# Waiting for the preceding group's landing in two loops of indirect row transfers of a graph network layer

**Trace summary.** The page is one execution under the profiler, slowest core; times in us unless marked ns, Lnnn a source line. Parts: engine busy times, 40 slices in busy tenths (PEclk is TensorE's granted clock), DMA queues, the critical chain, the costliest instruction groups (busy, mean ns, idle before and its releaser), DMA issues. The chain is left out here.

```text
span 1261.4 us, 20279 instructions
## 1 busy us (share of the span) xinstructions
PE 1015.3 (80%) x5020; PEld 626.2 (50%) x5020; DVE 942.9 (75%) x4244; ACT 690.3 (55%) x1522; POOL 941.4 (75%) x984
## 2 busy tenths in 40 slices
PE   5789999979999999999999206888778877878781
PEld 2334444438877877877877103444334433333330
DVE  3435454546999999999999833999787777877784
ACT  2345555532677877878878642555444444444441
POOL 6667777777776777777777777777777777777777
PEclk9889999989999999999999657999798698887885
DMA  5975656343577777777777442333232232222320
GB/s 129 193 190 181 187 175 189 97 140 113 178 224 215 227 213 228 226 208 226 229 213 218 135 143 59 89 87 88 74 87 73 74 75 73 74 74 75 74 67 29
DMA packets 131958, 178.21 MB, mean 141 GB/s; under 512 B 75125, under 2 KB 76852, under 8 KB 131841
## 3 DMA queue, kind: packets, MB, share of 16 engines
q1 hardware_dynamic: 97741, 130.13, 35.3%
q0 software_dynamic: 31360, 46.18, 14.8%
q10 hardware_dynamic: 2740, 0.60, 0.3%
HBM read 101.31 MB, written 77.56 MB: 142 GB/s over the span
## 5 line engine op out<-in xcount | busy, mean ns | idle before, releaser
L355 POOL DMA_INDIRECT wide<-in_x,src_i x196 | 185.2, 945 | 74.5 <-issue 57.6
L399 POOL DMA_INDIRECT out<-wide,put_at x196 | 192.7, 983 | 60.1 <-issue 58.2
L364 POOL DMA_INDIRECT agg_d<-wide,put_at x196 | 189.1, 965 | 64.0 <-issue 57.6
L392 POOL DMA_INDIRECT node_work<-agg_d,src_i x196 | 188.1, 960 | 59.7 <-issue 57.0
L380 POOL DMA_INDIRECT wide<-agg_d,dst_at x196 | 186.1, 949 | 59.8 <-issue 52.5
L665 ACT ACTIVATE node_work<-node_work,nshift,nscale 128x96 f32<-128x96 f32 x392 | 145.6, 454 | 83.2 <-DVE nshift L933 83.1
L711 ACT ACTIVATE nT<-ps 96x512 f32<-96x512 f32 x99 | 56.9, 591 | 148.7 <-PE ps L418 148.6
L808 DVE SCALAR_TENSOR_TENSOR ps<-hidden,ps 96x512 f32<-96x512 f32 x49 | 33.9, 692 | 127.2 <-ACT hidden L644 127.2
L418 PE MATMUL ps<-ident,node_work 128*96 128x128 f32 x196 | 34.8, 306 | 110.1 <-DMA node_work<-agg_d,src_i 110.1
L896 DVE BATCH_NORM_STATS2 bn<-ps 128x6 f32<-128x96 f32 x392 | 100.0, 260 | 17.7 <-PE ps L518 17.4
L671 ACT ACTIVATE node_work<-node_work,nscale 128x96 f32<-128x96 f32 x392 | 112.7, 360 | 0.0
(11 more groups left out here) (156 smaller groups left out, 2230.5 us busy)
## 6 DMA issues: line engine op xcount, KB each, us to landing
agg_d<-zeros SPq DMA_DIRECT2D x40, 480.0 KB
x_in<-in_x SPq DMA_DIRECT2D x49, 384.0 KB, 3.0
node_work<-agg_d SPq DMA_DIRECT2D x49, 384.0 KB, 4.7
agg_d<-node_work SPq DMA_DIRECT2D x49, 384.0 KB
out<-node_work SPq DMA_DIRECT2D x49, 384.0 KB
mask<-cont_d SPq DMA_DIRECT2D x49, 208.0 KB
mask<-cont_d SPq DMA_DIRECT2D x49, 192.0 KB, 3.2
ea<-in_edge_attr SPq DMA_DIRECT2D x48, 192.0 KB
```

The costliest lines, as they stand in the source:

```text
L355: pool.indirect_dma_start(rows[:, g * EJ + j, :], None, x, rows_at(src_i, g, j)).then_inc(xs_gathered[g % 2], 16)
L364: pool.indirect_dma_start(agg_d, rows_at(put_at, g, j), rows[:, g * EJ + j, :], None).then_inc(agg_added[g % 2], 16)
L392: pool.indirect_dma_start(ahead[:, g % AHEAD, j, :], None, x1_d, rows_at(src_i, g, j)).then_inc(x1s_gathered[g % 2], 16)
L399: pool.indirect_dma_start(out, rows_at(put_at, g, j), rows[:, g * EJ + j, :], None, bounds_check=N - 1, oob_is_err=False).then_inc(out_sca ...
```

**Starting point.**

| what | value |
|---|---|
| time, median of three runs | 1264.07 us |
| the profiled execution's own time | 1263.18 us |
| its span in the trace | 1261.4 us |
| GpSimd busy | 941.4 us, 75%, x984 |
| TensorE busy, granted clock | 1015.3 us, 80%, 0.905 |
| VectorE busy, ScalarE busy | 942.9 us, 75%; 690.3 us, 55% |
| busy share of the DMA engines, 260 to 514 us | 0.63 |
| the same, 514 to 745 us | 0.68 |
| the same, 760 to 1262 us | 0.29 |

**Task.**

```python
# layer 0
src, dst = edge_index[0], edge_index[1]
edge_input = jnp.concatenate([x[src], edge_attr], axis=-1)
messages = gelu(edge_input @ mW1 + mb1) @ mW2 + mb2
gates = sigmoid(gelu(edge_input @ gW1 + gb1) @ gW2 + gb2)
aggregated = segment_sum(messages * gates, dst, num_segments=N)
update = gelu(jnp.concatenate([x, aggregated], -1) @ uW1 + ub1) @ uW2 + ub2
x = layernorm(x + layernorm(x + update) * ln_g + ln_b)
# layer 1
score = K(x)[src] * Q(x)[dst] / sqrt(D) * E(edge_attr_96)
score = exp(clip(score.sum(-1, keepdims=True), -5, 5))
wV = segment_sum(V(x)[src] * score, dst)
Z = segment_sum(score, dst)
x = layernorm(x + wV / (Z + 1e-6))
```

**Patch.** Each group of the scatter of the aggregates waits for the landing of the group just before it, where it waited for the one two before. Each group of the gather by `dst` waits for the landing of the group just before it, where it waited for the one three before. The transfers, their sizes, their order and the semaphores that they add to are as they were.

```diff
             for g in range(EGROUPS):
                 pool.wait_ge(agg_copied, g + 1)
-                if g >= 2:
-                    pool.wait_ge(agg_added[g % 2], of_group(g - 2))
+                if g >= 1:
+                    pool.wait_ge(agg_added[(g - 1) % 2], of_group(g - 1))
                 for j in range(EJ):
                     pool.indirect_dma_start(agg_d, rows_at(put_at, g, j), rows[:, g * EJ + j, :], None).then_inc(agg_added[g % 2], 16)
...
             for g in range(EGROUPS):
                 pool.wait_ge(agg_added[g % 2], of_group(g))
-                if g >= 3:
-                    pool.wait_ge(xd_gathered[g % 3], of_group(g - 3, 3))
+                if g >= 1:
+                    pool.wait_ge(xd_gathered[(g - 1) % 3], of_group(g - 1, 3))
                 for s in range(2):
                     pool.wait_ge(x1_stored[s], needs[g % NEEDS][s])
```

**Forecast.** GpSimd's row transfers were taken to bound the kernel; 48 x 2.35 (scatter) + 48 x 1.85 (gather) = 202 us, less some 10 us, on 1264 us gave 1455 us, 8 times in 10 between 1395 and 1515 us.

**Effect.** New time over old: 1.2282, so slower.

The kernel after takes 1553.82 us (median of 8 runs, 1551.81 to 1560.46) against 1265.84 us for the kernel before in the same comparison: a ratio of 1.2282, 95% interval 1.2263 to 1.2300. It is slower by 288 us; the prediction was 1455 us, in a range that ended at 1515 us. The profiled execution has a span of 1548.5 us, 287.1 us more than before.

A forecast was written before the change was run, and what follows sets the result against it.

The forecast's parts named there:

- the loss reaches the end: Next loop on GpSimd begins 1.2 us after the last gather starts, so whatever scatter and gather lose carries through.
- the node update ends as before: Node update: its stores, one in 8.6 us, are slower than a scatter group (about 7.5 us); ends near 741 us.
- a landing of 3.3 us: Scatter, sharing DMA engines with 384 KB loads and stores: 2.35 us lost at each of 48 waits.
- Its 2.5 us: Median landing taken for stores and gathers on the aggregates' tensor; would lose 1.55 us a group.
- the 89 us of the forecast: Gather by dst: 48 waits losing 1.85 us each.
- 2.8 us were taken: Gather by dst: landing assumed per group, as its later part runs after the 384 KB transfers have ended.
- 0.3 us were taken: GpSimd's issue gap, added to the landing: a group loses the landing + 0.3 - 1.25 us.
- 10 us taken back: Both loops: some 10 us less loss because fewer transfers are in flight and land sooner.
- The other side: Rival in both loops: landings within 1.25 us, hidden by the 0.3 us gap; time stays 1264 us; same 0.02.

**Why the prediction was right in its mechanism and too small in its size.**

**Main cause.** The two loops, the scatter of the aggregates and the gather by `dst`, are bounded by GpSimd, which issued a row transfer every 1.25 to 1.29 us. With a wait for the preceding group, no transfer of the next group can be issued while the last one is in flight, 48 times in each loop, and nothing hides that flight. With little other traffic, the next issue of the scatter starts about 2.95 us after the start of the last one (0.95 us of issuing, 2.0 us idle) where it was 1.26 us. The scatter grew by 153.8 us and the gather by 132.3 us, together 286 of the 287 us by which the profiled execution grew. With the scatter's wait alone the kernel took 1419.5 us, with the gather's alone 1411.4 us, against 1262.1 us without either. With both waits kept but moved behind two more transfers it took 1315.3 us: the wait itself is cheap, and what costs is the flight that nothing covers.

The Trainium skill, page "DMA: Bandwidth & Descriptors", section "Anatomy of one DMA — SWDGE (gpsimd) path", puts a transfer issued by GpSimd at about 2.0 us plus bytes / 436e3 and says that most of the 2.0 us is the receipt of the last write. For 48 KB that gives an estimate of 2.1 us; the trace agrees while little else moves (a median of 2.2 us for the scatter with the node update held back). Beside the update it is too little: no landing of the scatter is given there, but from the last issue of a group to the next group's first are 0.95 + 3.83 = 4.78 us on average, 1.8 us more than undisturbed.

**Right: the loss reaches the end.** The forecast said that whatever the two loops lose is carried on, since the next loop on GpSimd follows at once, and that the node update ends as before. Its last store starts at 731.3 us (736.3 before), the next loop 1.3 us after the last gather.

**Wrong in size: the scatter.** The forecast took a landing of 3.3 us and a loss of 2.35 us a group, 113 us in all; the loss was 153.8 us, 3.2 us a group. With the node update held back until the scatter had landed, the scatter took 330.5 us, so the loss would have been 78.7 us (330.5 - 251.8), less than forecast. The other 75.1 us come from running beside the update, which loads and stores 384 KB at a time: GpSimd's gap was 2.19 us a group until 320 us and 3.83 us after. Whether the update's transfers or its work on the other engines stretch the gap was not told apart. The forecast knew of this traffic and gave it far too little. Its 2.5 us, read as the median of the stores and gathers on this tensor, was no landing of these two loops. The profile before gives medians for the update's loads and for the gather of the loop behind them, and none for the scatter:

```profile
node_work<-agg_d SPq DMA_DIRECT2D x49, 384.0 KB, 4.7
...
agg_d<-wide,put_at POOLq DMA_INDIRECT x196
wide<-agg_d,dst_at POOLq DMA_INDIRECT x196
node_work<-agg_d,src_i POOLq DMA_INDIRECT x196, 2.5
```

In that later loop the DMA engines were busy for 0.29 of the time, beside the update for 0.63 to 0.68.

**Wrong: a term was missing.** The gather's landings cost 97.3 us, near the 89 us of the forecast. That is partly luck: once the update had ended, a landing took 2.4 us (median) where 2.8 us were taken, and 0.75 us passed from there to the next issue where 0.3 us were taken. But the gather also reloads the register values that it waits for, those of four groups at a time, some 3.1 us each time. In the kernel before, GpSimd's sequencer began the first reload 6.5 us ahead of the engine's next transfer, and such reloads left no gap; with a wait at each group it has no lead, and the reload stands in the open behind a group's first transfer. With the reload behind the fourth transfer the kernel took 1516.2 us instead of 1553.8 us, and the gather 35.0 us less. The eleven gaps at reloads of four groups in the timeline of the kernel after give the same: ten of 3.2 to 3.5 us and one of 5.5 us, each less the usual 0.3 us, about 35 us. The Trainium skill, page "Advanced Engine Details and Errata", section "Sequencer Loop", says that the sequencer pushes engine instructions into a queue; the lead of 6.5 us before the change agrees. That a wait at each group takes the lead away is shown by the runs here.

**Wrong: 10 us taken back.** The forecast let fewer transfers in flight land sooner by 10 us in all. No row stood behind that, and no run shows such a gain.

The sum: 113 + 89 - 10 = 192 us forecast; 78.7 + 75.1 (scatter) and 97.3 + 35.0 (gather) = 286 us measured. The 94 us between them are 41 us of the scatter, 35 us of reloads, 10 us wrongly taken back and 8 us of the gather.

**The other side**, that nothing would be lost, did not come: it needed landings within 1.25 us, and the shortest of any transfer on this tensor is 2.3 us.

**What to carry to other kernels.**

A wait for the newest transfer costs its whole flight less what the issuing engine can still issue meanwhile. Let as many transfers stand between as the engine issues during the longest flight, which is found beside the heaviest traffic and not in a quiet stretch. Here two more transfers in between were enough once the node update had ended, where the gaps fell back to 0.3 us, but not beside it. Such a wait also takes the sequencer's lead away. What the sequencer does between the transfers, register loads above all, must then be looked for and priced, or put behind the last transfer, where it runs under the flight.

**What the runs showed of the hardware that was not expected.**

A reload of register values on GpSimd's queue takes some 3.1 us (a load of 1.84 us and small register operations). It left no gap while GpSimd's sequencer was ahead of its engine, and cost 35.0 us in this gather once it waited at every group. With the waits two transfers later it still cost 12.2 us, all beside the update. Between a landing as the profile gives it (2.2 us after the issue) and the next issue's start (2.95 us) lie some 0.75 us, if landings are counted from the issue's start; the forecast had 0.3 us there. And the same row scatter lands after 2.2 us (median) when it runs alone, with GpSimd idle for 2.0 us a group; beside the node update with its transfers of 384 KB GpSimd was idle for 3.83 us a group. Which part of the update matters most was not tried.
